# One packed front input in three column ranges, half tiles for the first two convolutions, and half-signs on GpSimd

## What was changed

The separate arrays of weights, context and small parameters become one array, ordered so that three column ranges are three loads: first the weights of tile 0, taps, bias and the earlier tokens; then the own tokens and the weights of tile 1; then everything else. Each half of the context carries three columns of its left neighbour, so that tiles 0 and 1 are projected into a bank for each token half and convolved half by half. Tiles 2 and 3 are projected and convolved whole. w_ff is issued after the second range instead of after the last input weights, and the rows of x (gate) after the first SiLU. The Sign activations on ScalarE are gone: GpSimd makes (w >= 0) - 0.5, and the copy of the ternary weights scales by 2. The order on ScalarE changes (the first absolute value stands ahead of the SiLU of tile 1), half of the gate statistics stand ahead of the threshold, and the warming matmuls are put elsewhere.

```diff
-SMALL_PARTS = {"taps": ET * DC, "conv_bias": ET, "w_x": ET * (DR + 2 * DS), "ident": P, "a_log": ET * DS, "mask": 1,
+FRONT_PARTS = {"w_in0": KM * P, "taps": ET * DC, "conv_bias": ET, "ctx0": KM * (DC - 1 + BEFORE),
+               "ctx1": KM * (DC - 1 + OWN), "w_in1": KM * P,
+               "w_in2": KM * P, "w_in3": KM * P, "w_x": ET * (DR + 2 * DS), "ident": P, "a_log": ET * DS, "mask": 1,
                "d_skip": ET}
-SMALL = sum(SMALL_PARTS.values())
+FRONT_LOADS = ("w_in0", "ctx1", "w_in2")
+FRONT = sum(FRONT_PARTS.values())
 EPS = 1e-5
 NEWTON = 4
-WARM_UP, KEEP_WARM, WARM_TO_X_DBL = 6, 4, 7
+WARM_UP, KEEP_WARM, WARM_TO_X_DBL = 6, {"ctx1": 7, "w_in2": 2, "u2": 4, "u3": 8}, 7
 EARLY = slice(0, (ET - 1) * P)
...
 PE_FIRST = {"ternary": {1: (1, (2, 3)), 2: (2, (0, 1)), 3: (2, (2, 3)), 5: (3, (0, 1, 2, 3))}}
-TAP_ORDER = ((0, 1), (0, 2), (0, 3), (1, 1), (1, 2), (1, 3), (2, 1), (2, 2), (3, 1), (2, 3), (3, 2), (3, 3))
+HALVED = 2
+TAP_ORDER = (*((e, half, k) for e in range(HALVED) for half in range(2) for k in range(1, DC)),
+             (2, 0, 1), (2, 0, 2), (3, 0, 1), (2, 0, 3), (3, 0, 2), (3, 0, 3))
 PE_SLOT = {"project_dt": 2, "turn_du": 7}
...
+def front_at(name):
+    return sum(list(FRONT_PARTS.values())[:list(FRONT_PARTS).index(name)])
 def by_dve(pair):
...
-        w_and_ctx = sb("w_and_ctx", [P, KM, DI + L])
-        small = sb("small", [P, SMALL])
+        front = sb("front", [P, FRONT])
         w_dt = sb("w_dt", [2 * DS + DR + 1, DI])
-        cT = w_and_ctx[:, :, P:P + L]
-        w_in = [w_and_ctx[:, :, 0:P]] + [w_and_ctx[:, :, L + e * P:L + (e + 1) * P] for e in range(1, ET)]
...
-            first = sum(list(SMALL_PARTS.values())[:list(SMALL_PARTS).index(name)])
-            return small[:, first:first + SMALL_PARTS[name]]
+            return front[:, front_at(name):front_at(name) + FRONT_PARTS[name]]
+        cT = front[:, front_at("ctx0"):front_at("ctx0") + KM * (2 * (DC - 1) + L)].rearrange("p (h k t) -> p k h t", h=2, k=KM)
+        w_in = [part(f"w_in{e}").rearrange("p (k c) -> p k c", k=KM) for e in range(ET)]
         ident = part("ident")
...
         proj = ps("proj", [P, BANK])
-        in_banks = [decay[:, 0, :], decay[:, 1, :], decay[:, 2, :], early_drive[:, 0, :]]
+        half_banks = [[decay[:, 0, :], early_drive[:, 1, :]], [decay[:, 1, :], start[:]]]
+        in_banks = [None] * HALVED + [decay[:, 2, :], early_drive[:, 0, :]]
         first_duT = decay[:, DECAY_RING - 1, 0:BEFORE]
...
-        ld_w_ctx = [sem(f"ld_w_ctx{k}") for k in range(KM)]
-        ld_w_rest = sem("ld_w_rest")
-        ld_small = sem("ld_small")
+        ld_first, ld_second, ld_third = ld_front = [sem(f"ld_front{i}") for i in range(len(FRONT_LOADS))]
         ld_w_dt = sem("ld_w_dt")
...
-            for k in range(KM):
-                sp.dma_start(w_and_ctx[:, k, 0:P + L], w_and_ctx_h[k * P:(k + 1) * P, 0:P + L]).then_inc(ld_w_ctx[k], 16)
-            sp.dma_start(small[:], small_h).then_inc(ld_small, 16)
-            sp.dma_start(w_and_ctx[:, :, P + L:],
-                         w_and_ctx_h[:, P + L:].rearrange("(k p) c -> p k c", p=P)).then_inc(ld_w_rest, 16)
+            bounds = [front_at(name) for name in FRONT_LOADS] + [FRONT]
+            for i, loaded in enumerate(ld_front):
+                cols = slice(bounds[i], bounds[i + 1])
+                sp.dma_start(front[:, cols], front_h[:, cols]).then_inc(loaded, 16)
             sp.dma_start(w_dt[2 * DS:, :], w_dt_h).then_inc(ld_w_dt, 16)
-            sp.wait_ge(ld_w_rest, 16)
+            sp.wait_ge(ld_second, 16)
             sp.dma_start(w_ff[:], w_ffn.rearrange("(e p) i -> p e i", p=P)).then_inc(ld_ff, 16)
+            sp.wait_ge(s_u, 1)
             sp.dma_start(gate[:], rows.rearrange("(e p) l -> p e l", p=P)).then_inc(ld_rows, 16)
...
-            pool.wait_ge(ld_small, 16)
+            pool.wait_ge(ld_third, 16)
             pool.tensor_scalar(masked_ident[:], ident, mask[:, 0:1], None, ALU.mult).then_inc(s_mask, 1)
...
                 pool.tensor_scalar(diag_d[:, e, :], ident, d_skip[:, e:e + 1], None, ALU.mult).then_inc(s_diag_d, 1)
+            pool.wait_ge(ld_ff, 16)
+            for e in range(ET):
+                pool.tensor_scalar(half_sign[:, e, :], w_ff[:, e, :], 0.0, 0.5, ALU.is_ge, ALU.subtract).then_inc(s_half_sign, 1)
             pool.wait_ge(s_ternary, ET)
...
         def _(act):
-            def tap(e):
-                act.wait_ge(s_in_proj[e], 1)
+            def tap(e, half=None):
+                cols = slice(0, L) if half is None else slice(half * BEFORE, half * BEFORE + BEFORE)
+                projected = in_banks[e][:] if half is None else half_banks[e][half][:, DC - 1:DC - 1 + BEFORE]
+                act.wait_ge(s_in_proj[e], 1 + (half or 0))
                 if e == 0:
-                    act.wait_ge(ld_small, 16)
-                act.activation(conv[:, e, :], in_banks[e], ACT.Identity, bias=conv_bias[:, e:e + 1],
+                    act.wait_ge(ld_first, 16)
+                act.activation(conv[:, e, cols], projected, ACT.Identity, bias=conv_bias[:, e:e + 1],
                                scale=taps[:, e, DC - 1:DC]).then_inc(s_tap[e], 1)
...
             def silu_u(e):
-                act.wait_ge(s_conv[e], DC - 1)
+                act.wait_ge(s_conv[e], (DC - 1) * (2 if e < HALVED else 1))
                 act.activation(u[:, e, :], conv[:, e, :], ACT.Silu).then_inc(s_u, 1)
...
-            def sign(e):
-                act.activation(sign_w[:, e, :], w_ff[:, e, :], ACT.Sign).then_inc(s_sign_w, 1)
             def copy_ternary(k):
                 act.wait_ge(s_ternary_turned, k + 1)
-                act.activation(ternary[:, k, :], ternary_banks[k], ACT.Copy).then_inc(s_ternary_copied, 1)
+                act.activation(ternary[:, k, :], ternary_banks[k], ACT.Copy, scale=2.0).then_inc(s_ternary_copied, 1)
...
             act.preload_act_table_set("silu_and_others")
-            tap(0)
-            tap(1)
+            for e in range(HALVED):
+                tap(e, 0)
+                tap(e, 1)
             silu_u(0)
             tap(2)
+            absolute(0)
             silu_u(1)
             tap(3)
-            absolute(0)
             absolute(1)
...
             absolute(2)
+            absolute(3)
             silu_u(3)
-            absolute(3)
-            for e in range(ET):
-                sign(e)
             act.wait_ge(s_x_proj, 1)
...
-            def project_in(e):
+            def project_in(e, half=None):
+                if half is None:
+                    out, moving = in_banks[e].rearrange("p (h t) -> p h t", h=2), cT[:, :, :, DC - 1:]
+                else:
+                    out, moving = half_banks[e][half][:, 0:DC - 1 + BEFORE], cT[:, :, half]
                 for k in range(KM):
-                    if e == 0:
-                        pe.wait_ge(ld_w_ctx[k], 16)
-                    elif k == 0:
-                        pe.wait_ge(ld_w_rest, 16)
-                    last = pe.matmul(in_banks[e], w_in[e][:, k, :], cT[:, k, :],
-                                     start=(k == 0), stop=(k == KM - 1))
+                    last = pe.matmul(out, w_in[e][:, k, :], moving[:, k], start=(k == 0), stop=(k == KM - 1))
                 last.then_inc(s_in_proj[e], 1)
...
             keep_warm(proj, WARM_UP)
+            pe.wait_ge(ld_first, 16)
+            project_in(0, 0)
+            keep_warm(y_sum, KEEP_WARM["ctx1"])
+            pe.wait_ge(ld_second, 16)
+            project_in(0, 1)
+            for half in range(2):
+                project_in(1, half)
+            keep_warm(y_sum, KEEP_WARM["w_in2"])
+            pe.wait_ge(ld_third, 16)
+            for e in range(HALVED, ET):
+                project_in(e)
             for e in range(ET):
-                project_in(e)
-            pe.wait_ge(ld_small, 16)
-            for e in range(ET):
-                if e < 2:
-                    keep_warm(y_sum, KEEP_WARM)
+                keep_warm(y_sum, KEEP_WARM.get(f"u{e}", 0))
                 pe.wait_ge(s_u, e + 1)
...
         def _(dve):
-            def add_tap(e, k):
+            def add_tap(e, half, k):
+                first, last = (half * BEFORE, half * BEFORE + BEFORE) if e < HALVED else (0, L)
                 if k == 1:
-                    dve.wait_ge(s_tap[e], 1)
+                    dve.wait_ge(s_tap[e], half + 1)
                 else:
-                    dve.wait_ge(s_conv[e], k - 1)
-                dve.scalar_tensor_tensor(conv[:, e, k:], in_banks[e][:, 0:L - k], taps[:, e, DC - 1 - k:DC - k],
-                                         conv[:, e, k:], ALU.mult, ALU.add).then_inc(s_conv[e], 1)
+                    dve.wait_ge(s_conv[e], (DC - 1) * half + k - 1)
+                begin = max(first, k)
+                source = (half_banks[e][half][:, DC - 1 + begin - first - k:DC - 1 + last - first - k] if e < HALVED
+                          else in_banks[e][:, begin - k:last - k])
+                dve.scalar_tensor_tensor(conv[:, e, begin:last], source,
```

(34 more changed lines are left out.)

## What the kernel has to compute

```python
# selective scan; hidden_states = ctx_1024, z = layernorm(x)
x = einsum('ed,bld->bel', in_proj_w, hidden_states)
xc = conv1d(pad(x, 3 on the left), conv_w, per channel)          # 4 taps
u = silu(xc + conv_b)
x_dbl = einsum('ke,bel->bkl', x_proj_w, u)                       # dt_lo, B, C
delta = softplus(einsum('er,brl->bel', dt_proj_w, dt_lo) + dt_proj_b)
state = state * exp(delta * A) + (delta * u) * B;  y_t = sum_n state * C
y = (y + D * u) * silu(z)
x = x + y
# feed-forward with ternary weights
threshold = 0.7 * mean(abs(w), -1)
q = where(w > threshold, 1, where(w < -threshold, -1, 0))
out = x + layernorm(x) @ q.T + bias
```

## The kernel as it stood

| | |
|---|---|
| median of 3 runs | 125.3 us (124.61 to 125.32) |
| profiled execution | 125.31 us, span 123.5 us on its slowest core (121.3 to 123.5 us over the cores) |
| busy, share of span | TensorE 82%, VectorE 85%, ScalarE 69%, GpSimd 67% |
| granted TensorE clock, mean of a core | 0.949 to 0.986 |
| bytes read and written | 8.37 MB and 0.56 MB |

### Profiler output for the unedited kernel

How to read it: one execution, slowest core, us unless ns; L and a number is a source line. 1 busy time by engine, 2 the same in 40 slices (tenths; PEclk the granted TensorE clock), 3 DMA queues, 4 the chain that set the end, 5 groups by cost and what they waited for, 6 DMA issues and landing times. The chain is left out here.

```text
span 123.5 us, 1551 instructions; the slowest of 8 cores (121.3 to 123.5 us)
## 1 busy us (share of the span) xinstructions
PE 101.8 (82%) x420; PEld 71.1 (58%) x420; DVE 104.5 (85%) x270; ACT 85.4 (69%) x197; POOL 82.5 (67%) x54
## 2 busy tenths in 40 slices
PE   6869999895999645999966999956999899699540
PEld 6324463484787434777854586834688577585110
DVE  2015794999969999669999999999999999999991
ACT  4020699995999679999997999943999895201020
POOL 0053000098594899999999999997999995375030
PEclk9985999999999995599999999999999999999996
DMA  3938880067999995000000000000000000000004
GB/s 103 173 142 184 197 291 8 11 73 107 293 159 324 352 179 135 1 0 5 0 0 0 0 3 0 0 3 0 0 3 5 0 0 3 0 0 0 0 0 170
DMA packets 3947, 9.03 MB, mean 73 GB/s; under 512 B 305, under 2 KB 1233, under 8 KB 3938
## 3 DMA queue, kind: packets, MB, share of 16 engines
q1 hardware_dynamic: 3938, 8.93, 29.1%
HBM read 8.37 MB, written 0.56 MB: 72 GB/s over the span
## 5 line engine op out<-in xcount | busy, mean ns | idle before, releaser
L627 PE MATMUL early_drive<-diag_b,duT 128*128 128x256 f32 x128 | 35.2, 402 | 9.5 <-DVE early_decay L805 7.4
L327 POOL TENSOR_TENSOR drive<-du,b_rows 128x1024 f32<-128x1024 f32 x16 | 38.0, 2385 | 4.5 <-DMA b_rows<-bc_scratch 3.7
L627 PEld LDWEIGHTS early_drive<-diag_b,duT 128*128 128x128 f32 x128 | 24.1, 198 | 16.6 <-DVE early_decay L805 9.3
L457 ACT ACTIVATE early_decay<-reach,a_pos 128x256 f32<-128x256 f32 x64 | 31.6, 496 | 0.0
L471 ACT ACTIVATE decay<-own_delta,a_pos 128x256 f32<-128x256 f32 x64 | 29.5, 462 | 2.2 <-DVE weighted L826 1.7
L340 POOL TENSOR_TENSOR weighted<-weighted,c_rows 128x1024 f32<-128x1024 f32 x12 | 28.3, 2356 | 3.9 <-DVE weighted L826 3.8
L647 PE MATMUL y_sum<-weighted,small 128*128 128x256 f32 x112 | 29.5, 390 | 0.0
L826 DVE TENSOR_TENSOR_SCAN weighted<-decay,drive 128x512 f32<-128x512 f32 x24 | 29.2, 1217 | 0.0
L805 DVE SCALAR_TENSOR_TENSOR early_decay<-early_decay,early_drive 128x256 f32<-128x256 f32 x64 | 25.6, 412 | 2.4 <-PE early_drive L627 2.1
L647 PEld LDWEIGHTS y_sum<-weighted,small 128*128 128x128 f32 x112 | 21.5, 195 | 5.3 <-issue 1.7
L749 DVE SCALAR_TENSOR_TENSOR conv<-decay,small,conv 128x511 f32<-128x511 f32 (+2 forms) x9 | 6.6, 747 | 8.9 <-ACT conv L409 8.7
(11 more groups left out here) (114 smaller groups left out, 150.2 us busy)
## 6 DMA issues: line engine op xcount, KB each, us to landing
b_rows<-bc_scratch SPq DMA_DIRECT2D x4, 512.0 KB, 10.6
c_rows<-bc_scratch SPq DMA_DIRECT2D x4, 512.0 KB, 14.5
w_ff<-in_w_ffn SPq DMA_DIRECT2D x1, 1024.0 KB, 7.4
gate<-in_rows SPq DMA_DIRECT2D x1, 1024.0 KB, 10.5
w_and_ctx<-in_w_and_ctx SPq DMA_DIRECT2D x2, 320.0 KB, 4.5
x1T<-in_xT SPq DMA_DIRECT2D x1, 512.0 KB, 18.7
out<-x1b SPq DMA_DIRECT2D x2, 256.0 KB, 2.1
w_and_ctx<-in_w_and_ctx SPq DMA_DIRECT2D x1, 384.0 KB, 6.3
```

The costliest lines, as they stand in the source:

```text
L327: pool.tensor_tensor(drive[:, group % DRIVE_RING], du[:, et % 2, BEFORE:].unsqueeze(1).broadcast_to([P, GN, OWN]), b_rows[:, g * GN:(g + 1 ...
L457: act.activation(early_decay[:, k % EARLY_RING, :], reach[:, et % 2, :], ACT.Exp, scale=a_pos[:, et, n:n + 1]).then_inc(s_early_decay, 1)
L627: last = pe.matmul(early_drive[:, pair % 2, c * PN * P:(c + 1) * PN * P], duT[:, et % 2, c, :], diag_b[:, g, c, j:j + PN, :].rearrange("p ...
```

## Forecast, written ahead of the run

A serial chain before the recurrence was taken as the bound, its shift reaching the end undiminished: x_dbl 20.4 instead of 22.73 us, softplus maximum 25.0 instead of 26.73, gain 1.7 to 2.2, so 123.4 us, range 121.7 to 125.2.

## On the chip

New time over old: 1.017, so slower.

| | before | after |
|---|---|---|
| median | 125.1 us (4 runs) | 127.15 us (4 runs) |
| ratio | | 1.017 (95% interval 1.0122 to 1.0218) |
| profiled execution, span of its slowest core | 125.31 us, 123.5 us | 127.31 us, 125.5 us |
| mean span of its eight cores | 122.45 us | 124.11 us |

Forecast were 123.4 us and a range of 121.7 to 125.2. The change made the kernel 1.7% slower. (A median here counts every run; a ratio leaves out the slow ones, such as one of the four after, at 131.53 us.)

A forecast was written before the change was run, and what follows sets the result against it.

The forecast's parts named there:

- the sum: Chain before the recurrence: w_ff landing, ScalarE operations, tap sums, SiLU and projection put x_dbl at 20.4 instead of 22.73 us.
- the wait for w_ff: ScalarE's absolute values of tile 0 wait for w_ff, issued near 7 us and estimated to land at 13.9 us.
- ScalarE's work: After w_ff lands, absolute, SiLU and copy on ScalarE take 2.2 us.
- VectorE's taps: Four tap sums on VectorE behind ScalarE's copy take 3.0 us, the last tap ending at 19.1 us.
- the last SiLU and projection: Between the last taps and x_dbl: SiLU and projection take 1.3 us, putting x_dbl at 20.4 us.
- The halves: Loads and convolution: a 0.4 MB first load and halves of about 0.4 us per engine start taps near 6.5, not 8.85 us.
- The signs: Signs moved from ScalarE (2.18 us) to GpSimd cost at most 2.4 us each there, just hidden.
- The forecast's way to slower: w_ff no earlier than 15.8 us, TensorE idle and losing clock, signs late, first sums slipping a microsecond: 126.4 us; slower by over 1%: 0.11.

## Looking back

### Why the prediction was wrong

**The main cause.** The kernel became 1.7% slower (127.15 against 125.1 us) for two reasons, each of its own worth about 1.1%. The change put more warming matmuls (products that nobody reads, meant to hold TensorE's granted clock: with all but the first six gone it fell to 0.50 on every core) into TensorE's program, ahead of products that were ready and started behind them: eight ahead of the last x_dbl product and the same seven as before behind it. And it put the first absolute value of w_ff ahead of the copy of tile 3 on ScalarE, where it waits for w_ff. With the warming around the last product taken out alone the ratio to before was 1.0058 (1.0019 to 1.0098); with the absolute value put back alone it was 1.0054 (1.0005 to 1.0104). With the absolute value back, the warming around the last product cut to three and two matmuls and eight put where TensorE had to wait anyway, it was 0.9969 (0.9914 to 1.0024), the median of all ten runs 125.54 us beside 125.11.

**The step that failed first: warming matmuls had no term in the sum.** The prediction added up the wait for w_ff, ScalarE's work and VectorE's taps and gave the last SiLU and projection 1.3 us, which put x_dbl at 20.4 us. That the warming was "put elsewhere" was seen and not priced. On the core that the sum was made for (core 3), VectorE's taps ended at 19.13 us, where 19.1 was forecast. That this agrees is luck in part: the first absolute value started at 14.35 us instead of 13.9, then ScalarE's three operations took 1.94 us instead of 2.2 and the four taps 2.84 instead of 3.0. But x_dbl started at 22.48 instead of 20.4, 3.35 us after the taps. Of this the warming ahead of the last product (sixteen passes, 2.05 us in all, running when the last u came) is 1.23 us: with the warming around that product taken out, x_dbl followed the last SiLU by 1.76 us instead of 2.99. The other 2.12 us are SiLU and projection themselves, a term that was too small at 1.3.

It also mattered that the signs had left ScalarE: before, they held x_dbl back after the last product (x_dbl started 3.22 us after the last SiLU), so the seven warming matmuls behind that product ended before x_dbl was ready (on core 3 at 23.00 us, x_dbl at 23.30) and cost nothing. After, x_dbl came 2.99 us after the last SiLU, now held by TensorE, and those seven reached past it: its transposes waited, and the softplus maximum (VectorE's first operation of the softplus) came 4.65 us after x_dbl instead of 4.00, on every core. Removing the signs could have brought x_dbl 1.46 us nearer to the last SiLU (3.22 to 1.76); the warming took 1.23 of that ahead of the product and 0.65 behind it, more than all of it.

**The second failed step: the baseline was the slowest core of one execution, which had lost its clock.** The forecast took 2.3 us off an x_dbl at 22.73 us, that of core 3. There the granted clock was 0.56 between 8.4 and 12.3 us, and the projections were late (the eight passes of tiles 1 and 2 took 5.40 us from 8.43, on core 0 at a clock of 1.00 3.70 us from 8.09); the other seven cores had x_dbl at 20.37 to 22.30, the mean of the eight was 21.62. Against the mean, x_dbl at 20.4 is a gain of 1.2 us, not 2.3. The best variant (first absolute value put back, warming sized to the gaps) reached such an x_dbl, 20.27 on average, and its mean span was 121.61 us against 122.45 in the profiled executions; but over its ten executions it was 121.80, against 121.98 in thirteen of the kernel before run beside it, and none of the ten took less than 123.82 us. So even with the warming mended the forecast of 123.4 us was too low.

**The halves: the start was right, the price of a half too low.** The taps were forecast to start at 6.5 us instead of 8.85 and started at 6.4 to 7.5. But a half tap took 0.48 us a piece (three in 1.43 us, start to start), not the 0.4 assumed, where a whole one of the same tiles had taken 0.74 (three in 2.23): halving two tiles added about 1.3 us of work to VectorE, which on core 3 after the change was busy for 10.2 of the 12.3 us from the start of its first tap to the end of its last. VectorE also waited 0.9 to 2.4 us for tile 0's second half, behind its load and seven warming matmuls; without these seven it waited 0 to 1.06 us. Together this left nothing of the earlier start: with the ScalarE order repaired, the last SiLU began at 18.26 us on average, against 18.40 before.

**What held.** w_ff landed at 13.81 us on the slowest core (forecast 13.9) and between 12.7 and 14.9 on the others, and it did hold up the copy of tile 3, on six of eight cores; the slowest, core 6, is not among them. The forecast had priced that as less than the gain; on the mean of the cores VectorE waited 0.94 us for it, and the last SiLU came 1.23 us earlier with the order put back, more than the repaired front gains there. The signs took GpSimd 1.9 us each (bound 2.4) and VectorE did not wait for them.

**The forecast's way to slower** was another: w_ff not before 15.8 us, TensorE losing its clock for want of work, late signs, 126.4 us. ScalarE was blocked, but the rest did not come about in the changed kernel: w_ff had landed by 14.9 us on every core, VectorE did not wait for the signs, and the granted clock read 1.00 on all eight cores from 9.8 to 25 us. The time was lost to the matmuls meant to keep that clock and to the wait on ScalarE itself. That the kernel became slower was thus not forecast by this path.

**Why the two causes did not add.** With both repaired and no warming around the last product, x_dbl came 2.1 us earlier than after the change, and the time was still 126.08 us (ratio 1.0096). On six of eight cores the granted clock fell to 0.50 (the trace's records of it read 1.00 or 0.50 and nothing between) for a part or all of 22 to 28 us, after a stretch in which TensorE had run only short products with waits between (0.69, 0.68 and 0.38 us on core 0). On the other two it stayed at 1.00, behind waits as long (0.69, 0.68 and 0.38 us on core 3): what decides whether the clock falls behind such waits is not shown. On the six the transposes of the ternary weights then took mostly 0.63 us for two passes instead of 0.39, and the first transposition of du (delta times u), behind them in the program, started 0.43 to 1.95 us after du was ready, on the other two 0.05 us after. With the gaps filled, the clock read 1.00 on all eight cores from 7.4 to 31 us, and the first sum of the recurrence followed the maximum by 4.27 us on average instead of 5.09.

**What stays open.** Part of the time of the slowest core differs from core to core for a reason that no run isolates: on core 6 of the changed kernel the seven warming matmuls ahead of the second range took 3.19 us, on core 0 1.72, and core 6 was the slowest by 1.0 us. A variant with fewer of these and the gaps filled was not run, and so it is not known whether it would beat the kernel before. Nor were the new loads, the halves and the signs on GpSimd run each without the others; what the halves cost is read from the traces alone.

### What to carry to other kernels

In the changed kernel sixteen warming passes took 2.05 us, and the last x_dbl product, whose input came meanwhile, started 1.23 us later for them; three and two matmuls in the gaps there cost 0.10 us. So put a warming matmul where TensorE waits for something that is certain to come later, size it to that wait, and size it anew with every change that makes its neighbours ready earlier. When an engine's work is removed, look at what had been hiding under it; here seven warming matmuls had been free only because the signs were slow. And take the baseline of a sum over all cores, not from the slowest core of one execution, which may be slow for a reason that the change does not touch.

### What the runs showed of the hardware that was not expected

Fourteen warming passes on the same tile took 3.19 us on core 6 and 1.72 on core 0 of the same execution of the changed kernel (0.228 and 0.123 us a pass), although the granted clock reads 1.00 for both in that stretch. The trace's records of the clock begin at 9.79 us on core 6 and at 4.60 us on core 0, and the column reads 1.00 also from 4 to 9.7 us of core 6, where there is no record. The products of four passes of 259 columns took 2.09 us from 4.78 on core 6, 1.10 from 9.66 and 1.04 from 10.60; on core 0 they took 1.14 us from 4.60 and 1.04 from 7.14 and from 8.02. In that stretch of core 6 the durations tell more than the column.

A VectorE product of two tensors in SBUF took 1.26 us when it began before GpSimd's first product of the recurrence, and 2.88 us when it began during it. These are cores 3 and 1 of the kernel before:

```profile
31.61 1.26 DVE L754 TENSOR_TENSOR diag_b<-masked_ident,b_turned 128x1024 f32<-128x1024 f32 x1
```

```profile
29.04 5.66 POOL L327 TENSOR_TENSOR drive<-du,b_rows 128x1024 f32<-128x1024 f32 x2 [0.55 <-DVE du L787]
...
29.59 2.88 DVE L754 TENSOR_TENSOR diag_b<-masked_ident,b_turned 128x1024 f32<-128x1024 f32 x1
```

On core 3 GpSimd's first product of the recurrence began at 32.33 us, on core 1 at 29.04. Before, four of eight cores had the long one (2.88 to 2.89 us, begun 0.55 to 0.56 us after GpSimd's product), and four the short one (1.26 us, begun 0.45 to 1.00 us ahead of GpSimd's product, which started while the short one ran). After, all eight had the long one (2.88 to 3.28 us, begun 0.17 to 0.56 us after GpSimd's product), and the first scan came 0.27 us later for it and what goes with it. Why the order of the two starts makes this difference is not shown.
